# Thirteen instead of eight split sums per block in a mixture-of-experts layer, seven low parts made by accumulating DMA

## The diff under test

Seven more chunks of a block (2, 6, ... 26) are split in a second way: ScalarE rounds the sum (`d_high`), ScalarE writes minus the rounded part to `d_lo` (`d_minus_high`), and an accumulating DMA that GpSimd issues adds the full sum onto it (`dma_low`). Chunks 15 and 31 are no longer split, so 13 are split in all. The order of the mixes within four chunks is now n, n+1, n+3, n+2 instead of n+2, n+3, n, n+1, and the first block's first mixes come at steps 10 and 11 instead of 8 and 9. W2 is loaded in seven DMAs instead of one; the raw columns that are to be split go to the ring, as do two buffers of the start.

```diff
-MIX_ORDER = [c for n in range(0, CHUNKS, 4) for c in ((n + 2, n + 3, n, n + 1) if n in DMA_SUMS else range(n, n + 4))]
+MIX_ORDER = [c for n in range(0, CHUNKS - 4, 4) for c in (n, n + 1, n + 3, n + 2)] + list(range(CHUNKS - 4, CHUNKS))
-SPLIT_CHUNKS = range(3, CHUNKS, 4)
+SPLIT_CHUNKS = (3, 7, 11, 19, 23, 27)
+DMA_SPLITS = tuple(range(2, CHUNKS - 4, 4))
+SPLITS = DMA_SPLITS + SPLIT_CHUNKS
+MINUS_LAG, DMA_LOW_LAG = 3, 5
-FIRST_MIXES = range(8, 10)
+FIRST_MIXES = range(10, 12)
...
# GpSimd
+            def dma_low(b, c):
+                n = b * len(DMA_SPLITS) + DMA_SPLITS.index(c)
+                pool.wait_ge(d_minus_ok, n + 1)
+                pool.dma_start(d_lo[:, n % SPLIT_BUFS, :], sum_slot(c), accum_op=ALU.add).then_inc(d_lo_ok[n % SPLIT_BUFS], 16)
...
+                    if c - DMA_LOW_LAG in DMA_SPLITS:
+                        dma_low(b, c - DMA_LOW_LAG)
                     if not IN_DMA_SUM[c] and not (b == blocks - 1 and c >= CHUNKS - END_SUMS):
                         add(b, c)
...
# ScalarE
+            def d_high(b, c):
+                k = DMA_SPLITS.index(c)
+                n = b * len(DMA_SPLITS) + k
...                                              # await_mix of the chunk two splits back
+                await_sum(act, b, c)
+                round_off(d_hi[:, n % SPLIT_BUFS, :], sum_slot(c), d_hi_ok)
+
+            def d_minus_high(b, c):
+                n = b * len(DMA_SPLITS) + DMA_SPLITS.index(c)
+                act.wait_ge(d_hi_ok, n + 1)
+                act.activation(d_lo[:, n % SPLIT_BUFS, :], d_hi[:, n % SPLIT_BUFS, :].bitcast(F32), ACT.Copy, scale=-1.0
+                               ).then_inc(d_minus_ok, 1)
...
-            act.wait_ge(w2_in, 16)
-            round_off(w2_hi[:], w2_sb[:, SPLIT_CHUNKS.start:SPLIT_CHUNKS.stop:SPLIT_CHUNKS.step, :], w2_hi_ok)
+            act.wait_ge(w2_in, 7 * 16)
+            round_off(w2_hi[:], w2_raw, w2_hi_ok)
...
+                    if c - HI_LAG in DMA_SPLITS:
+                        d_high(b, c - HI_LAG)
+                    if c - MINUS_LAG in DMA_SPLITS:
+                        d_minus_high(b, c - MINUS_LAG)
...
# TensorE, in mix
+                elif c in DMA_SPLITS:
+                    k = b * len(DMA_SPLITS) + DMA_SPLITS.index(c)
+                    te.wait_ge(d_hi_ok, k + 1)
+                    te.wait_ge(d_lo_ok[k % SPLIT_BUFS], (k // SPLIT_BUFS + 1) * 16)
+                    hi, lo = d_hi[:, k % SPLIT_BUFS, :], d_lo[:, k % SPLIT_BUFS, :]
...
+                if c in SPLITS:
+                    w = SPLITS.index(c)
+                    mm = passes(acc[par][:], w2_hi[:, w, :], w2_lo[:, w, :], hi, lo, **ends)
```

More of the change, by code:

```diff
@@ L63 @@
 POOL_SUMS = IN_DMA_SUM.count(False)
-MIX_ORDER = [c for n in range(0, CHUNKS, 4) for c in ((n + 2, n + 3, n, n + 1) if n in DMA_SUMS else range(n, n + 4))]
+MIX_ORDER = [c for n in range(0, CHUNKS - 4, 4) for c in (n, n + 1, n + 3, n + 2)] + list(range(CHUNKS - 4, CHUNKS))
 MIX_AT = [MIX_ORDER.index(c) for c in range(CHUNKS)]
-SPLIT_CHUNKS = range(3, CHUNKS, 4)
+SPLIT_CHUNKS = (3, 7, 11, 19, 23, 27)
+DMA_SPLITS = tuple(range(2, CHUNKS - 4, 4))
+SPLITS = DMA_SPLITS + SPLIT_CHUNKS
+WHOLE = tuple(range(0, CHUNKS, 4)) + tuple(range(1, CHUNKS, 4)) + (15, 31, 30)
 SPLIT_BUFS = 2
 HI_LAG, LO_LAG = 2, 4
+MINUS_LAG, DMA_LOW_LAG = 3, 5
 END_SUMS = 2
@@ L147, in build @@
         w1_lo = sb("w1_lo", [P, CHUNKS, P], F32R)
-        w2_sb = sb("w2_sb", [P, CHUNKS, D])
-        w2_hi = sb("w2_hi", [P, len(SPLIT_CHUNKS), D], F32R)
-        w2_lo = sb("w2_lo", [P, len(SPLIT_CHUNKS), D], F32R)
+        w2_sb = sb("w2_sb", [P, len(WHOLE), D])
+        w2_hi = sb("w2_hi", [P, len(SPLITS), D], F32R)
+        w2_lo = sb("w2_lo", [P, len(SPLITS), D], F32R)
         wa = sb("wa", [P, 3 * D + EXPERTS])
@@ L175, in build @@
         tab_rstd = sb("tab_rstd", [tab_p, tab_tiles])
-        tab_xn = sb("tab_xn", [tab_p, tab_tiles, D])
-        tab_xnT = sb("tab_xnT", [P, tab_tiles, tab_p])
+        tab_xn = ring_flat[0:tab_p, 0:tab_tiles * D].rearrange("p (j d) -> p j d", j=tab_tiles)
+        tab_xnT = ring_flat[:, PART_SLOTS * BLK:PART_SLOTS * BLK + tab_tiles * tab_p].rearrange(
+            "p (j r) -> p j r", j=tab_tiles)
+        w2_raw = ring_flat[:, PART_SLOTS // 2 * BLK:PART_SLOTS // 2 * BLK + len(SPLITS) * D].rearrange(
+            "p (n d) -> p n d", n=len(SPLITS))
         ids = sb("ids", [P, blocks * TILES], I32)
@@ L227, in build @@
         s_lo = sb("s_lo", [P, SPLIT_BUFS, BLK], F32R)
+        d_hi = sb("d_hi", [P, SPLIT_BUFS, BLK], F32R)
+        d_lo = sb("d_lo", [P, SPLIT_BUFS, BLK], F32R)
         z = [ctx.enter_context(nc.psum_tensor(f"z{i}", [P, BLK], F32)) for i in range(ZBUFS)]
@@ L271, in build @@
         dma_sum_ok = sem("dma_sum_ok")
+        d_hi_ok, d_minus_ok = sem("d_hi_ok"), sem("d_minus_ok")
+        d_lo_ok = [sem(f"d_lo_ok_{n}") for n in range(SPLIT_BUFS)]
         end_s_ok = sem("end_s_ok")
@@ L349, in _ @@
                          w1.rearrange("e d f -> d e f")).then_inc(w1_in, 16)
-            sp.dma_start(w2_sb[:], w2.rearrange("e (c f) d -> f (e c) d", f=P)).then_inc(w2_in, 16)
+            w2_v = w2.rearrange("e (c f) d -> f c e d", f=P)
+            each = CHUNKS // EXPERTS
+            for n in (0, 1):
+                sp.dma_start(w2_sb[:, n * EXPERTS:(n + 1) * EXPERTS], w2_v[:, n]).then_inc(w2_in, 16)
+            sp.dma_start(w2_sb[:, 2 * EXPERTS:2 * EXPERTS + 2], w2_v[:, 3, 3::4]).then_inc(w2_in, 16)
+            sp.dma_start(w2_sb[:, 2 * EXPERTS + 2], w2_v[:, 2, EXPERTS - 1]).then_inc(w2_in, 16)
+            one_less = EXPERTS - 1
+            sp.dma_start(w2_raw[:, 0:one_less], w2_v[:, 2, 0:one_less]).then_inc(w2_in, 16)
+            for n in (0, 1):
+                sp.dma_start(w2_raw[:, one_less + 3 * n:one_less + 3 * n + 3], w2_v[:, 3, each * n:each * n + 3]
+                             ).then_inc(w2_in, 16)
             for j in range(0, tab_tiles, TAB_STORE):
@@ L459, in body @@
                         pool.wait_ge(dma_sum_ok, (b * len(DMA_SUMS) + DMA_SUMS.index(c - DMA_RUN)) * 16)
+                    if c - DMA_LOW_LAG in DMA_SPLITS:
+                        dma_low(b, c - DMA_LOW_LAG)
+                    elif CHUNKS + c - DMA_LOW_LAG in DMA_SPLITS and not first(b):
+                        dma_low(b - 1, CHUNKS + c - DMA_LOW_LAG)
                     if not IN_DMA_SUM[c] and not (b == blocks - 1 and c >= CHUNKS - END_SUMS):
@@ L532, in s_high @@
                 round_off(s_hi[:, n % SPLIT_BUFS, :], sum_slot(c), s_hi_ok)
+            def d_high(b, c):
+                k = DMA_SPLITS.index(c)
+                n = b * len(DMA_SPLITS) + k
+                if k >= SPLIT_BUFS:
+                    await_mix(act, b, DMA_SPLITS[k - SPLIT_BUFS])
+                elif not first(b):
+                    await_mix(act, b - 1, DMA_SPLITS[k - SPLIT_BUFS])
+                await_sum(act, b, c)
[5 more added lines that the diff above has]
+                               ).then_inc(d_minus_ok, 1)
             act.wait_ge(pool_consts, 5)
@@ L587, in body @@
                         s_high(b - 1, CHUNKS + c - HI_LAG)
+                    if c - HI_LAG in DMA_SPLITS:
+                        d_high(b, c - HI_LAG)
+                    elif CHUNKS + c - HI_LAG in DMA_SPLITS and not first(b):
+                        d_high(b - 1, CHUNKS + c - HI_LAG)
+                    if c - MINUS_LAG in DMA_SPLITS:
+                        d_minus_high(b, c - MINUS_LAG)
+                    elif CHUNKS + c - MINUS_LAG in DMA_SPLITS and not first(b):
+                        d_minus_high(b - 1, CHUNKS + c - MINUS_LAG)
                     if c == at["yT"] and not first(b):
@@ L783, in _ @@
             w1_low(range(6, EXPERTS))
-            low(w2_lo[:], w2_sb[:, SPLIT_CHUNKS.start:SPLIT_CHUNKS.stop:SPLIT_CHUNKS.step, :], w2_hi[:], w2_hi_ok, 1, w2_lo_ok)
+            low(w2_lo[:], w2_raw, w2_hi[:], w2_hi_ok, 1, w2_lo_ok)
             def body(b, par, rows_left=True, front_left=True):
@@ L916, in mix @@
             def mix(b, par, c):
-                if split(b, c):
-                    n = SPLIT_CHUNKS.index(c)
-                    te.wait_ge(s_lo_ok, b * len(SPLIT_CHUNKS) + (n + 1))
+                ends = dict(start=c == MIX_ORDER[0], stop=c == MIX_ORDER[-1])
+                if c in SPLIT_CHUNKS:
+                    k = b * len(SPLIT_CHUNKS) + SPLIT_CHUNKS.index(c)
+                    te.wait_ge(s_lo_ok, k + 1)
+                    hi, lo = s_hi[:, k % SPLIT_BUFS, :], s_lo[:, k % SPLIT_BUFS, :]
+                elif c in DMA_SPLITS:
[3 more added lines that the diff above has]
+                    hi, lo = d_hi[:, k % SPLIT_BUFS, :], d_lo[:, k % SPLIT_BUFS, :]
                 else:
@@ L923, in mix @@
                     te.wait_ge(yT_ok, b - 1)
[L924 to L927, removed]
+                if c in SPLITS:
+                    w = SPLITS.index(c)
+                    mm = passes(acc[par][:], w2_hi[:, w, :], w2_lo[:, w, :], hi, lo, **ends)
                 else:
```

(2 more changed lines are left out.)

## What the kernel has to compute

```python
def _L0_ffn_ref(x, Wg, W1, b1, W2, b2):
    probs = jax.nn.softmax(jnp.einsum('btd,de->bte', x, Wg), axis=-1)
    top_p, _ = jax.lax.top_k(probs, 2)
    top_p = top_p / jnp.sum(top_p, axis=-1, keepdims=True)
    out = jnp.zeros_like(x)
    for i in range(2):
        w_in = x * top_p[..., i:i + 1]
        h = jax.nn.gelu(jnp.einsum('btd,edf->ebtf', w_in, W1) + b1[:, None, None, :], approximate=False)
        out = out + jnp.einsum('ebtf,efd->btd', h, W2) + jnp.sum(b2, axis=0)
    return out
...
h = h + _L0_attn_ref(_layernorm(h), ...)
h = h + _L0_ffn_ref(_layernorm(h), ...)
```

## Baseline

| | |
|---|---|
| time, median of 3 (lowest to highest) | 910.01 us (910.0 to 910.19) |
| profiled execution: its own time, its span | 909.7 us, 907.9 us |
| granted TensorE clock, mean | 0.996 |
| busy: TensorE matmul | 889.7 us (98%) |
| busy: VectorE | 832.1 us (92%) |
| busy: ScalarE | 709.6 us (78%) |
| busy: GpSimd | 628.3 us (69%) |
| chain that ended last | TensorE 92%, VectorE 3% |

### Its profile

One profiled execution on the slowest core, in us unless ns is written; L12 is line 12 of the kernel. 1 busy time (PEld: TensorE's weight loads), 2 busy tenths in 40 slices (PEclk: granted clock), 3 DMA queues, 4 the chain that ended last, 5 costly groups with the idle time before them and its releaser, 6 DMA issues.

```text
span 907.9 us, 10784 instructions
## 1 busy us (share of the span) xinstructions
PE 889.7 (98%) x3488; PEld 602.2 (66%) x3488; DVE 832.1 (92%) x1264; ACT 709.6 (78%) x822; POOL 628.3 (69%) x605
## 2 busy tenths in 40 slices
PE   6899999999999999999999999999999999999998
PEld 5566666667666666766667666666766766666664
DVE  5798989999998999999999898999999999998996
ACT  2677888787878878788787888878787886878884
POOL 3577677786766777577776767778577677846754
PEclk9899999999999999999999999999999999999999
DMA  7654353534435254352535435353452525424351
GB/s 227 192 116 83 70 116 69 129 71 102 96 70 114 62 127 93 73 111 62 128 69 118 103 61 114 70 124 74 94 105 65 125 55 129 93 47 85 67 105 35
DMA packets 35371, 87.32 MB, mean 96 GB/s; under 512 B 4221, under 2 KB 14529, under 8 KB 35314
## 3 DMA queue, kind: packets, MB, share of 16 engines
q0 software_dynamic: 18752, 66.33, 35.6%
q1 hardware_dynamic: 16562, 20.30, 7.1%
HBM read 29.47 MB, written 6.82 MB: 40 GB/s over the span
## 4 chain that ended last, share of the span: by engine, by line
PE 92%; DVE 3%; POOL 1%; DMA 1%; issue 1%; ACT 1%; DVEq 0%; POOLq 0%; ACTq 0%
PE acc L929 35%; PE z L834 13%; PE z L836 13%; PE z L835 13%; PE acc L835 3%; PE acc L836 3%; PE acc L834 3%; PE even L841 2%; DVE ring L715 2%; PE odd L893 1%; PE even L862 1%; PE odd L876 1%; PE odd L878 1%; PE odd L877 1%; PE odd L862 1%
## 5 line engine op out<-in xcount | busy, mean ns | idle before, releaser
L522 ACT ACTIVATE ring<-ring,cols 128x1024 f32<-128x1024 f32 x512 | 572.9, 1144 | 150.4 <-DVE ring L715 150.1
L715 DVE TENSOR_TENSOR ring<-z,w_raw 128x1024 f32<-128x1024 f32 x512 | 603.7, 1214 | 34.8 <-DMA ring<-ring 11.9
L415 POOL TENSOR_TENSOR ring<-ring 128x512 f32<-128x512 f32 x318 | 441.3, 1428 | 200.5 <-ACT ring L522 108.5
L929 PE MATMUL acc<-ring,w_sb 128*128 128x512 f32 x770 | 391.9, 592 | 0.0
L834 PE MATMUL z<-x_hi,w_hi 128*128 128x512 f32 x512 | 335.2, 655 | 2.0 <-DVE ring L715 1.7
L835 PE MATMUL z<-x_lo,w_hi 128*128 128x512 f32 x512 | 202.8, 396 | 0.0
L836 PE MATMUL z<-x_hi,w_lo 128*128 128x512 f32 x512 | 202.7, 396 | 0.0
L929 PEld LDWEIGHTS acc<-ring,w_sb 128*128 128x128 f32 x770 | 145.1, 188 | 36.8 <-issue 3.1
L834 PEld LDWEIGHTS z<-x_hi,w_hi 128*128 128x128 f32 x512 | 97.6, 191 | 83.3 <-issue 57.2
L835 PEld LDWEIGHTS z<-x_lo,w_hi 128*128 128x128 f32 x512 | 97.8, 191 | 74.6 <-issue 71.2
L627 DVE TENSOR_TENSOR s_lo<-ring,s_hi 128x512 fp32r<-128x512 f32 x127 | 115.1, 906 | 5.9 <-ACT s_hi L482 5.9
(11 more groups left out here) (129 smaller groups left out, 563.9 us busy)
## 6 DMA issues: line engine op xcount, KB each, us to landing
ring<-ring POOLq DMA_DIRECT2D x96, 512.0 KB, 4.6
w_raw<-gate_by_token SPq DMA_DIRECT2D x15, 512.0 KB, 3.6
out_h<-w_raw SPq DMA_DIRECT2D x15, 256.0 KB, 2.3
row_q_k_v_by_id<-ring SPq DMA_DIRECT2D x5, 448.0 KB
w_raw<-in_L_ffn_W SPq DMA_DIRECT2D x1, 2048.0 KB, 8.3
rows<-row_q_k_v_by_id,ids_now POOLq DMA_INDIRECT x60
ring<-in_L_tok_pe SPq DMA_DIRECT2D x2, 280.0 KB
row_q_k_v_by_id<-ring SPq DMA_DIRECT2D x5, 52.0 KB
```

What stands on the lines that cost most here:

```text
L415: pool.tensor_tensor(sum_slot(c), sum_slot(c), part_slot(c), ALU.add).then_inc(s_ok, 1)
L522: act.activation(both_slots(c), both_slots(c), ACT.Gelu, bias=b1_col[:, c:c + 1]).then_inc(g_ok, 1)
L715: dve.tensor_tensor(both_slots(c), both, gate_all[:, par], ALU.mult).then_inc(zs_ok, 1)
L929: mm = te.matmul(acc[par][:], w2_sb[:, c, :], sum_slot(c), **ends)
```

## Measured

The kernel now needs 12.9% more time.

The changed kernel takes 1026.22 us (1025.12 to 1028.69) against 910.01 us: a ratio of 1.1285, 95% interval 1.1267 to 1.1303. It is 116 us slower.

The account below looks back on a forecast made before the run. TensorE was taken to bound the kernel: 910.0 - 12.2 for more split mixes + 1 for the start made 898.8, and some 1.5 us for waits gave 900.3 us, between 895.5 and 911.

Parts of the forecast that it names:

- 0.86 us for a whole and 0.71 us for a split mix: Middle blocks' chain of waits: every piece is TensorE's, a whole mix holding it 0.86 us, a split one 0.71 us.
- 12.2 us forecast: TensorE's path: 208 split mixes in place of 127, so 81 x 0.15 = 12.2 us come off.
- what the change adds: Added work lies on other engines: ScalarE 7.4 us a block, GpSimd's seven DMA issues 6.4 us; VectorE loses two subtractions.
- ScalarE at about 95%: ScalarE's load per block: 12 more operations at about 0.62 us, 7.4 us, raise it from 81% to about 95%.
- Waits for DMA sums that are mixed earlier: TensorE mixes DMA sums two steps earlier and ScalarE's copies come in bursts: some 1.5 us of waits.
- The start: Ahead of the first block, ScalarE and VectorE split 13 chunks of weights instead of 8: about 1 us more.
- The way to a slower kernel that was named: ScalarE at 95% and late sums set the pace: 0.2 us at 96 DMA sums, 19 us, 918 us; slower's chance 0.22.

## Review

### Why the prediction was wrong

It forecast 900.3 us, faster; the kernel took 1026.22 us, slower by 116 us. The main cause is that the low parts made by DMA land after TensorE has come to their mix: this costs 83.7 us. Point by point:

- That TensorE bounds the kernel before, with 0.86 us for a whole and 0.71 us for a split mix, is right, and splitting does relieve it: with the seven DMAs of a block taken out, and all else of the change in place, TensorE's busy time falls from 889.7 to 880.6 us, 9.1 of the 12.2 us forecast. Its idle time grows by 8.1 us there, so that the profiled span falls by 1.0 us only, and the median time by 2.2 us, to 907.85 us.
- The step that failed is the one on what the change adds: it put the seven added DMAs of a block down as GpSimd's load, 6.4 us a block with GpSimd still under 90% busy, and asked no further. Load was not the question. The low part is on the path of its own mix: ScalarE writes minus the high part, GpSimd comes to the DMA when its addition and, for five of the seven in a block, a DMA sum are done (in some steps a gather too), and the DMA lands 5.3 us later in the median. In one instance in the middle of the trace it was issued 4.7 us after its data were ready, and landed at 505.29 us, while TensorE, done with its work ahead of this mix at 501.92 us, stood for 3.51 us. TensorE waited so 41 times, 88.8 us in all, and ran at a granted clock of 0.59 over the 6.6 us behind that one wait. With these chunks mixed four steps later and a third buffer for their parts, nothing left out, the kernel took 942.55 us: the late low part costs 83.7 us.
- The same step missed a second cost, that of the issues. With the same DMAs onto a spare buffer that nobody awaits, in the order of the change, the kernel took 940.75 us, 32.9 us more than without the DMAs (907.85 us). With the awaited DMAs mixed four steps later it took 34.7 us more, and cutting them there to 8 of 512 columns gave back 0.2 us. So the cost comes with the issues, not with the bytes. How it reaches the time is not settled: TensorE's share of the chain that ended last is 69% without the DMAs, 48% with them onto the spare buffer and 22% with the mixes later, which points to the loop of gate multiplication, gelu, addition and DMA sum, in which GpSimd works.
- The trace of the kernel before showed the danger. By its chain of waits TensorE began the hidden product of chunk 19 at 501.08 us, and by its timeline GpSimd began the addition of chunk 15 at 502.02 (the two rows stand below), so TensorE runs about four steps ahead. The mix stands six steps behind the DMA's issue; the two steps left are some 3.4 us (estimate, from steps of 1.7 us), less than the 4.6 us that a DMA sum took from issue to landing, and every delay of GpSimd comes on top.

```profile
501.08 0.23 PE z L834
...
502.02 1.62 POOL L415 TENSOR_TENSOR ring<-ring 128x512 f32<-128x512 f32 x1
```

- ScalarE at about 95% was nearly right: with the seven DMAs taken out it is busy for 92% of a stretch in which TensorE is never idle. Waits for DMA sums that are mixed earlier were forecast at some 1.5 us. The new order alone, on the kernel before, costs 2.4 us (912.59 against 910.15 us), and in the kernel without the seven DMAs TensorE waits 6.5 us for DMA sums. The start was forecast to grow by 1 us: the first gate multiplication starts at 41.0 instead of 40.8 us.
- The way to a slower kernel that was named, ScalarE and late DMA sums at 918 us, is not what happened. In the changed kernel TensorE waits 1.8 us in all for DMA sums; with the mixes of the low parts four steps later it waits 22.0 us for them, so some of that way shows once the low parts are in time.

Together: 83.7 us for the late low part, 34.7 us for the issues, and -2.2 us for the rest of the change (907.85 against 910.01) make 116.2 us. These are steps from one kernel to the next, so they must add up; with the wait taken away first and the issues kept (the spare buffer) they are 85.5, 32.9 and -2.2 us.

That the low part's DMA was late by its place in GpSimd's program is borne out by issuing it one step earlier, ahead of the DMA sum: the wait fell from 88.8 to 19.4 us and the median landing from 5.3 to 3.4 us. The kernel still took 985.02 us; TensorE's waits for DMA sums rose from 1.8 to 44.8 us there.

### What to carry to other kernels

When work is moved onto a DMA, follow one datum through it: when its input is ready, when the in-order engine that issues it gets there, when it lands, and when the consumer arrives; GpSimd's busy share of 71% here says nothing of this. If the consumer is the bounding engine, its use of the datum has to be moved back by the whole of that latency, and a wait there can cost its clock as well. Where bytes are as cheap as here, price a DMA by its issue on the engine that issues it, and by what that engine then does later, before its bytes.

### What the runs showed of the hardware

- The landing of these DMAs depended on what was ahead of them more than on their size. In the changed kernel 256 KB landed 3.3 us after the issue at 537.09 us, with no other DMA of GpSimd's under way, and 5.5 us after the issue at 499.76 us, 2.2 us behind the issue of a 512 KB sum and 1.0 us behind that of a gather. Issued one step earlier, ahead of the DMA sum, they landed in 3.4 us in the median, and behind it in 5.3 us; cut to 4 KB, still behind it, the median is still 4.0 us (2.0 to 6.2). The Trainium skill, "DMA: Bandwidth & Descriptors", section "Anatomy of one DMA — SWDGE (gpsimd) path", has 2.0 us plus bytes over 436 GB/s, an estimate of 2.6 us for 256 KB; the trace shows 3.2 us at best and 5.3 us in the median, and the measurement decides.
- GpSimd's additions went from a mean of 1,397 ns without the added DMAs to 1,599 ns with the narrow ones, but this is not a slower addition: the record of an addition right behind an issue starts before that of the issue ends (at 545.70 and 545.96 us in one instance of the kernel that mixes later), and additions not behind an issue, where the timeline lists them one by one, took 1.29 us in the median in both.
- VectorE's subtraction for a split sum took 0.69 us in the median, with and without the added DMAs. All those over 0.8 us, and no other, started while a GpSimd addition was under way: 34 of 96 without the DMAs, 1.51 us on average, and 32 of 96 with the narrow ones, 2.08 us on average. That is what lifts the mean from 976 to 1,150 ns.
- TensorE's passes started 0.43 us apart instead of 0.23 right behind a wait of 3.5 us, at a granted clock of 0.59 over 6.6 us: the changed kernel, with a mean granted clock of 0.953, has 32.5 us more busy time than the one that mixes these chunks later, with 0.995. Not every wait did this: with the low-part DMAs issued one step earlier TensorE waited 64.2 us for DMAs of GpSimd, at a mean granted clock of 0.991.
